# A GNN layer and its gate on one core: a node tile's stages spread over seven steps in place of four, and the gate's columns moved into another PSUM bank

## What was changed

Each tile's stages now lie over eight steps (lags 0 to 7) in place of five (lags 0 to 4). `pairx` is made one step ahead of `up`, the two halves of `up` half a step apart, `n1` and `turn_h` a step behind what they need or half of one, `n2` and `turn_x` likewise, the two halves of `lift` half a step apart, and `gate` after that. VectorE's layer norms are cut in two (`rows_in`, `rows_out`), with the making of the next one-hots between them, while GpSimd makes the roots; they serve tile t's first norm and tile t-2's second (before, t-1's). The gate's columns go to bank 4 beside `y`, and the hand-written ending becomes ordinary steps in which absent tiles are passed over.

```diff
--- before.py
+++ after.py
@@ -50,6 +50,8 @@
 BW = PLANES * W
 XGRP = 5
 XBATCH = -(-NT // STEP)
+
+DEPTH = 7
 
 
 def gnn_moe(nc, x, src, dst, dst_row, dst_at, sph_b, sph_a, rbf, fac, w_down, b_down, w_up0, b_up0, w_up1, w_uph,
@@ -287,28 +289,25 @@
             for b in range(whole * RING, PAIRS):
                 body(b // RING, b % RING)
 
-        def stages(eng, bucket, stage, ending):
-
-
-
-            def step(i, half, part=4):
-                loop = not isinstance(i, int)
-                for q in range(part):
-                    bucket(i, 4 * half + q)
-                    for lag, run in stage[q]:
-                        if loop or 0 <= 2 * i + half - lag < NT:
+        def stages(bucket, stage, loop):
+
+
+
+            def step(n_, i, half):
+                for q in range(4):
+                    if n_ is None or 4 * n_ + q < PAIRS:
+                        bucket(i, 4 * half + q)
+                    for lag, run, over in stage[q]:
+                        if n_ is None or 0 <= n_ - lag < NT + over:
                             run(2 * i + half - lag, (half - lag) % 2)
 
-            for n_ in range(4):
-                step(n_ // 2, n_ % 2)
-            with eng.Fori(2, (PAIRS - 1) // RING) as i:
-                step(i, 0)
-                step(i, 1)
-            for n_ in range((PAIRS - 1) // RING * 2, NT - 1):
-                step(n_ // 2, n_ % 2)
-            step((NT - 1) // 2, (NT - 1) % 2, part=PAIRS - 4 * (NT - 1))
-            for run, t in ending:
-                run(t, t % 2)
+            for n_ in range(DEPTH // 2 * 2 + 2):
+                step(n_, n_ // 2, n_ % 2)
+            with loop(DEPTH // 2 + 1, (NT - 1) // 2) as i:
+                step(None, i, 0)
+                step(None, i, 1)
+            for n_ in range((NT - 1) // 2 * 2, NT + DEPTH):
+                step(n_, n_ // 2, n_ % 2)
 
         def choose(eng, fused, apart):
 
@@ -482,7 +481,7 @@
                     spill_gather(c)
                 roots(2 * NT)
 
-            choose(gp, lambda: roots(NT + 1), general)
+            choose(gp, lambda: roots(NT + 2), general)
 
             gp.wait_ge(s["zfill_m"], 16)
             gp.wait_ge(s["tok_rdy"], 1)
@@ -532,7 +531,7 @@
             act.dma_start(srt.rearrange("(p a) r -> p (a r)", p=L).rearrange("p (n c) -> p n c", c=zcols),
                           zeros.unsqueeze(1).broadcast_to([L, ZREPS, zcols])).then_inc(s["zfill"], 16)
 
-            for n_, k in (("agg_sb", 1), ("up_sb", 2), ("sil_out", 2), ("th_sb", 1), ("tx_sb", 1),
+            for n_, k in (("agg_sb", 1), ("up_sb", 2), ("sil_out", 2), ("th_sb", 1), ("tx_sb", 2),
                           ("h_sb", 2), ("mt_sb", 2), ("mh_sb", 2)):
                 act.sem_inc(s[n_], k)
 
@@ -635,12 +634,8 @@
                 return run
 
             def fused():
-                stages(act, take_sums, (((1, squares(0)), (3, turned_x)), ((1, squares(1)), (2, turned_h)),
-                                        (), ((3, gelu(0)), (3, gelu(1)), (1, silu))),
-                       [(squares(0), NT - 1), (squares(1), NT - 1), (gelu(0), NT - 4), (gelu(1), NT - 4), (silu, NT - 2),
-                        (turned_x, NT - 3), (turned_h, NT - 2), (gelu(0), NT - 3), (gelu(1), NT - 3), (silu, NT - 1),
-                        (turned_x, NT - 2), (turned_h, NT - 1), (gelu(0), NT - 2), (gelu(1), NT - 2),
-                        (turned_x, NT - 1), (gelu(0), NT - 1), (gelu(1), NT - 1)])
+                stages(take_sums, (((2, squares(0), 0),), ((4, turned_h, 0), (6, gelu(0), 0)), ((2, squares(1), 0),),
+                                   ((3, silu, 0), (6, gelu(1), 0), (5, turned_x, 0))), act.Fori)
 
             def general():
                 act.wait_ge(s["sp_add"], TILES * PAIRS)
@@ -805,25 +800,25 @@
                     done.then_inc(s["up_ps"], 1)
                 return run
 
-            def n1(t, par, gates=3):
-
+            def n1(t, par):
                 pe.wait_ge(s["red_sb"], 2 * t + 2)
                 pe.wait_ge(s["n1_read"], t + 1)
-                pe.wait_ge(s["g_read"], t + 4 - gates)
                 for k in range(3):
                     done = nc.tensor.matmul(ps[3][:, 0:D], node[par][:, k, :, :, :].rearrange("p q h w -> p (q h w)"),
                                             wn1[:, k, :], start=(k == 0), stop=(k == 2))
                 done.then_inc(s["n1_ps"], 1)
 
 
-            def turn_h(t, par):
+            def turn_h(t, par, alone=0):
                 pe.wait_ge(s["sil_out"], t + 1 + 2)
-                pe.wait_ge(s["tx_sb"], t + 1)
+                pe.wait_ge(s["tx_sb"], t + 1 + alone)
                 turn(hs[par], 5).then_inc(s["th_ps"], 1)
 
-            def n2(t, par):
+
+            def n2(t, par, alone=0):
                 pe.wait_ge(s["th_sb"], t + 1 + 1)
                 pe.wait_ge(s["y_read"], t + 1)
+                pe.wait_ge(s["g_read"], t + 1 + 2 * alone)
                 for k in range(2):
                     done = nc.tensor.matmul(ps[4][:, 0:D], ht[par][:, k, :], wn2[:, k, :], start=(k == 0), stop=(k == 1))
                 done.then_inc(s["y_ps"], 1)
@@ -836,36 +831,29 @@
                                                 a[:, k, :], start=(k == 0), stop=(k == 1))
                 return done
 
-            def turn_x(t, par):
+            def turn_x(t, par, alone=0):
                 pe.wait_ge(s["xf_ready"], t + 1)
-                pe.wait_ge(s["th_sb"], t + 1 + 1)
+                pe.wait_ge(s["th_sb"], (min(t + 2, NT) if isinstance(t, int) else t + 2 - alone) + 1)
                 turn(xf[par], 5).then_inc(s["tx_ps"], 1)
 
             def lift(h):
                 def run(t, par):
-                    pe.wait_ge(s["tx_sb"], t + 1 + 1)
+                    pe.wait_ge(s["tx_sb"], t + 1 + 2)
                     pe.wait_ge(s["h_sb"], 2 * t + h + 1)
                     hidden(ps[6 + h], hx[par], h * HALF).then_inc(s["h_ps"], 1)
                 return run
 
-            def gate(t, par, ahead=2):
-
+            def gate(t, par, alone=0):
                 pe.wait_ge(s["h_sb"], 2 * t + 2 + 2)
-                pe.wait_ge(s["n1_read"], (min(t + ahead, NT - 1) if isinstance(t, int) else t + ahead) + 1 + 1)
+                pe.wait_ge(s["y_read"], (min(t + 2, NT) if isinstance(t, int) else t + 2 - alone) + 1)
                 pe.wait_ge(s["g_read"], t + 3)
                 for m in range(HID // L):
-                    done = nc.tensor.matmul(ps[3][:, 0:NE], hh[:, m, :], wgs[:, m, :], start=(m == 0), stop=(m == HID // L - 1))
+                    done = nc.tensor.matmul(ps[4][:, D:D + NE], hh[:, m, :], wgs[:, m, :], start=(m == 0), stop=(m == HID // L - 1))
                 done.then_inc(s["g_ps"], 1)
 
             def fused():
-                stages(pe, sums, (((1, up(0)), (3, turn_x), (4, gate)), ((1, up(1)), (2, turn_h)),
-                                  ((1, n1), (2, n2)), ((3, lift(0)), (3, lift(1)))),
-
-                       [(n1, NT - 2), (n2, NT - 3), (up(0), NT - 1), (up(1), NT - 1), (lift(0), NT - 4), (lift(1), NT - 4),
-                        (lambda t, par: n1(t, par, gates=4), NT - 1), (turn_x, NT - 3), (lambda t, par: gate(t, par, ahead=3), NT - 4),
-                        (turn_h, NT - 2), (n2, NT - 2), (lift(0), NT - 3), (lift(1), NT - 3),
-                        (turn_x, NT - 2), (gate, NT - 3), (turn_h, NT - 1), (n2, NT - 1), (lift(0), NT - 2), (lift(1), NT - 2),
-                        (turn_x, NT - 1), (gate, NT - 2), (lift(0), NT - 1), (lift(1), NT - 1), (gate, NT - 1)])
+                stages(sums, (((2, up(0), 0),), ((3, n1, 0), (4, turn_h, 0), (7, gate, 0), (6, lift(0), 0)),
+                              ((2, up(1), 0), (4, n2, 0)), ((6, lift(1), 0), (5, turn_x, 0))), pe.Fori)
 
 
             def spill_sums(c, q):
@@ -884,13 +872,13 @@
                 def tile(t, par):
                     up(0)(t, par)
                     up(1)(t, par)
-                    n1(t, par, gates=1)
-                    turn_h(t, par)
-                    n2(t, par)
-                    turn_x(t, par)
+                    n1(t, par)
+                    turn_h(t, par, alone=1)
+                    n2(t, par, alone=1)
+                    turn_x(t, par, alone=1)
                     lift(0)(t, par)
                     lift(1)(t, par)
-                    gate(t, par, ahead=0)
+                    gate(t, par, alone=1)
 
                 tiles(pe, NT, tile)
 
@@ -1207,13 +1195,16 @@
 
 
 
-            def layer_norms(n_, h, f):
+
+            def rows_in(n_, h, f, g=None):
                 sm, k = s["ln_v"], 3 * n_
                 if h:
                     t, par = h
                     dve.wait_ge(s["n1_ps"], t + 1 + 2)
                     dve.wait_ge(s["sil_out"], t + 1)
                     dve.tensor_tensor(u[par], ps[3][:, 0:D], bn1[:, :], ALU.add).then_inc(s["n1_read"], 1)
+                if g:
+                    take_g(*g)
                 if f:
                     t, par = f
                     row = res[:, bass.ds(t, 1), :].rearrange("p a d -> p (a d)")
```

(30 more changed lines are left out.)

## The program it belongs to

```python
# graph layer, x = layernorm(input)
_x = x @ W_down + b_down                                   # 3125 x 64
l0_pair = _x[j] * rbf_r * factor_r                         # per edge, 64
agg0 = segment_sum(l0_pair, i)                             # 64 per node
agg1 = segment_sum(l0_pair[:, None, :] * sph_v1, i)        # 3 x 64
aggh = segment_sum(l0_pair[:, None, :] * sph_v0, i)        # 5 x 64
l0_node = _x * agg0 @ W_up0 + b_up0
l1_node = sum(square(_x[:, None, :] * agg1 @ W_up1), axis=1)
lh_node = sum(square(_x[:, None, :] * aggh @ W_uph), axis=1)
h = silu(layernorm(concat(l0, l1, lh) @ W_n1 + b_n1) * ln_g + ln_b)
x = input + h @ W_n2 + b_n2 + x
# mixture, xf = layernorm(x)
H = gelu(xf @ W1 + b1)                                     # 1024 wide
probs = softmax(H @ Wg + bg); e = argmax(probs)
out = x + probs[e] * (H @ Wd[e] + bd[e])
```

## Baseline

| | before |
|---|---|
| runs, us | 1497.85, 1501.14, 1502.82 (median 1501.14) |
| profiled execution: its own time, span | 1501.18 us, 1499.4 us |
| busy over the span: PE, PEld, DVE, ACT, POOL | 891.7, 759.0, 635.2, 424.0, 498.7 us |
| granted TensorE clock, mean of the span | 0.719 of full |
| chain that ended last, by engine | PE 41%, POOL 26%, issue 18%, DVE 8%, DMA 4% |

### Profiler output for the unedited kernel

How to read it: one execution, slowest core, us unless ns; L and a number is a source line. 1 busy time by engine, 2 the same in 40 slices (tenths; PEclk the granted TensorE clock), 3 DMA queues, 4 the chain that set the end, 5 groups by cost and what they waited for, 6 DMA issues and landing times.

```text
span 1499.4 us, 22573 instructions
## 1 busy us (share of the span) xinstructions
PE 891.7 (59%) x6746; PEld 759.0 (51%) x6747; DVE 635.2 (42%) x1683; ACT 424.0 (28%) x982; POOL 498.7 (33%) x535
## 2 busy tenths in 40 slices
PE   1615222222223222107899999999999850999997
PEld 1614212222122221105677777777777750899986
DVE  7608445554445544406555455545555330111111
ACT  0122211222112221101344334424443420344431
POOL 0006777777777777750000000000000015111111
PEclk9997555555555555556777677767777765999999
DMA  9997233332333322593111111111110615111110
GB/s 334 300 266 236 92 111 119 118 110 91 109 119 119 111 90 79 113 178 104 44 43 49 42 41 40 46 42 43 39 46 6 225 41 190 35 53 51 52 49 26
DMA packets 112764, 149.97 MB, mean 100 GB/s; under 512 B 28498, under 2 KB 75304, under 8 KB 112470
## 3 DMA queue, kind: packets, MB, share of 16 engines
q1 hardware_dynamic: 65414, 88.38, 19.1%
q10 hardware_dynamic: 30608, 35.58, 9.3%
q0 software_dynamic: 16704, 25.54, 5.1%
HBM read 90.93 MB, written 59.15 MB: 100 GB/s over the span
## 4 chain that ended last, share of the span: by engine, by line
PE 41%; POOL 26%; issue 18%; DVE 8%; DMA 4%; POOLq 1%; ACT 1%; DVEq 1%; SPq 0%; ACTq 0%
POOL sorted_edges L459 25%; PE bank L835 8%; PE bank L927 6%; PE bank L803 6%; PE bank L791 5%; PE bank L814 4%; PE bank L857 4%; DMA pair_table_parts<-arena 3%; PE bank L691 2%; PE bank L828 2%; DVE work L1196 1%; POOL r L478 1%; PE bank L707 1%; POOLq L459 1%; POOL v L476 1%
## 5 line engine op out<-in xcount | busy, mean ns | idle before, releaser
L459 POOL DMA_INDIRECT sorted_edges<-work x416 | 415.7, 999 | 246.6 <-issue 246.6
L757 PE MATMUL bank<-arena 128*128 128x64 bf16 x1248 | 74.6, 239 | 332.9 <-DVE work L1117 148.5
L757 PEld LDWEIGHTS bank<-arena 128*128 128x128 bf16 x1248 | 69.0, 129 | 337.3 <-ACT arena L556 148.0
L835 PE MATMUL bank<-work,w_sb 128*128 128x128 f32 x1728 | 210.5, 282 | 4.7 <-ACT work L663 2.9
L835 PEld LDWEIGHTS bank<-work,w_sb 128*128 128x128 f32 x1728 | 205.8, 197 | 12.0 <-issue 6.8
L476 POOL TENSOR_SCALAR v<-mv 128x2 f32<-128x2 f32 x26 | 10.2, 394 | 509.5 <-DVE mv L1236 478.1
L791 PE MATMUL bank<-work,arena 128*64 128x144 f32 x1176 | 129.3, 373 | 54.0 <-DVE work L1181 51.7
L626 ACT ACTIVATE work<-bank,b1c 128x128 f32<-128x128 f32 x432 | 118.9, 379 | 139.0 <-PE bank L835 138.9
L791 PEld LDWEIGHTS bank<-work,arena 128*64 128x64 f32 x1176 | 94.5, 178 | 76.0 <-issue 72.4
L803 PE MATMUL bank<-work,wup 64*128 64x64 f32 (+2 forms) x300 | 96.5, 474 | 38.2 <-DVE work L1196 37.0
L1181 DVE TENSOR_TENSOR work<-arena 128x864 f32<-128x864 f32 x98 | 103.7, 1058 | 33.6 <-PE bank L791 28.2
(11 more groups left out here) (172 smaller groups left out, 1279.6 us busy)
## 6 DMA issues: line engine op xcount, KB each, us to landing
arena<-in_dst_row SPq DMA_DIRECT2D x52, 512.0 KB, 5.6
sorted_edges<-arena ACTq DMA_DIRECT2D x1, 21756.0 KB, 82.5
arena<-sorted_edges SPq DMA_DIRECT2D x98, 222.0 KB, 2.5
arena<-in_edge_attr SPq DMA_DIRECT2D x26, 512.0 KB
sorted_tokens<-zeros_m ACTq DMA_DIRECT2D x1, 8481.0 KB, 52.0
arena<-in_L_ffn_Wd SPq DMA_DIRECT2D x8, 1024.0 KB, 11.9
work<-sorted_tokens SPq DMA_DIRECT2D x29, 257.0 KB, 2.6
sorted_edges<-work POOLq DMA_INDIRECT x416
```

The lines of the kernel that those rows point to most:

```text
L459: gp.indirect_dma_start(out=srt[:, :], out_offset=bass.IndirectOffsetOnAxis(ap=posi[par][:, c:c + 1], axis=0), in_=rec[par][:, c, :], in_o ...
L757: done = nc.tensor.matmul(ps[5 + n % 2][:, t * P:(t + 1) * P], pick[n][:, t, :], xwin[n][:, j, :], start=(j == 0), stop=(j == 2))
L835: done = nc.tensor.matmul(out_[:, m * L:(m + 1) * L], w1_sb[:, k, (lo + m) * L:(lo + m + 1) * L], a[:, k, :], start=(k == 0), stop=(k == 1))
```

## Timing with the edit

Faster: a run takes 10.1% less time than it did.

The kernel after takes 1350.41 us (median of four runs, 1345.24 to 1353.12) against 1501.47 us before on the same chip: a ratio of 0.8993, interval 0.8959 to 0.9028, or 151 us less. The spans of the profiled executions differ by 148.0 us (1499.4 and 1351.4), all of it in the second part: that ran from 677.4 to 1233.9 us before and runs from 677.3 to 1085.6 us now.

What follows compares the result with a forecast made beforehand. The prediction took TensorE to bound the second part, at a mean granted clock of 0.75. From 1501 us it took 100 (4.2 us a step over 24 steps) and added 20 for the ending: about 1420 us, between 1385 and 1480.

Steps and rivals of the forecast that it cites:

- the clock's return: Second part's loop: mixing the stages wins back some 3 us of about 5.2 us a step lost at half speed.
- a longer ending: End of the second part, 60 us before: three more steps there, put at 20 us more.
- The wait's removal: TensorE's wait for VectorE's product before `up`'s first half goes, 1.2 us a step, the product being made a step ahead.
- The strongest way to the other side: Loop and ending: clock falls as often, split norms bring a microsecond's wait a step, ending paid fully; about 1520 us; slower 0.06.

## Afterwards

### Why the prediction had the way right and the size too small

The forecast was 1420 us in a range of 1385 to 1480; the kernel takes 1350.41 us where it took 1501.47 us.

- Main cause, shown: TensorE's clock. Before, a row of sums and `up` (products that use half of the array, 64 of 128) with the gate and a wait in it brought the clock from 2.4 down to 1.2 GHz once a step. The gate's 16 matmuls give 8 columns each and take about 2 us. The mean clock of the loop was 0.73 to 0.75; it is 1.00 now. With the same matmuls, TensorE's busy time in the second part went from 499 to 382 us, so about 117 of the 148 us between the two spans.
- That the gate's place decides it, and no wait is needed: with the old order of stages and the product for `up` a step ahead, TensorE was busy 100.00 of 100 us and the clock still 0.76, at 18.30 us a step against 21.33. With the gate alone moved, from the sums to in front of the hidden layer, the clock was 1.00 and the step 16.17 us, though TensorE waited 1.3 us a step and the gate's columns lay in the old bank. With 14 of the gate's 16 matmuls left out and the order kept, it was 1.00 too.
- The wait was the smaller part, but not nothing for the clock: a wait of 1.49 us forced into the new order brought the clock down in a part of the steps (0.86 on the mean of one 100 us window, 17.82 us a step). So before, the wait and the gate probably acted together; how much of the slow time was the wait's is not shown.
- The step of the prediction that failed is a term of its sum, the clock's return. The prediction priced the half speed at 5.2 us a step and took only 3 us of that as coming back, an estimate with no row behind it; all of it came. The mean step went from 21.33 to 14.65 us, 6.7 us less. Of these, 1.4 us are the wait for VectorE's product (22.9 us in 16 waits), where 1.2 us were forecast, and 5.3 us are the same matmuls at a higher clock. Over 24 steps that is 160 us, where 100 us were forecast.
- The other term, a longer ending, was about right in size: 20 us more were forecast for three more steps, and from the last sums to the end of the second part it is 22.9 us more (88.8 against 65.9 us). What the prediction did not count is that these stages are moved, not added: the ending runs 202 matmuls more and what lies before it 202 fewer. What lies before the ending is 171 us shorter, and 24 steps at 6.7 us give 160 of them; the other 11 us fit the emptier first steps. 171 less 22.9 gives the 148 us. The ending still costs: in the window from 1050 to 1100 us, in which it ends, the granted clock is 0.62 and TensorE is busy 22 us.
- The wait's removal was forecast rightly, for half the reason. The prediction gave it to the product being made a step ahead. Put back into the step of `up`, the product was ready in time all the same, 0.96 us before TensorE came to it, and the loop's step stayed 14.64 us. That VectorE runs ahead in the new order because the norms are cut in two, with one-hots made while GpSimd works, is likely but not shown by itself. In the old order the step ahead did remove the wait.
- The strongest way to the other side, a new wait from the cut norms and a clock as low as before, did not come: TensorE waited for nothing from 760 to 1000 us.
- Behind the clock and that wait stands a third effect that the prediction did not see. At the full clock the old order, with only the gate moved, meets two waits of 0.7 and 0.6 us (for the sums of the squares that follow `up`, and for the squares): 16.17 us a step, against 14.65 us and no wait with all of the change. The half-step spacing of those stages is the likely reason; no run spaces them alone.

### What to carry to other kernels

Where a profile shows TensorE busy but its granted clock below full, find the stretch in which it falls, and see what stands in it: here half-array sums, a gate of 8 columns a matmul, and a wait. Try moving one stage (here the gate) between dense ones first: it is a small edit, and here it brought the clock from 0.76 to 1.00. When such a stretch costs a known time at half speed, work out the sum for all of it coming back and for none; a part needs a reason of its own. A busy share near 100% is no sign that TensorE is at its limit: with before's order and no wait it was busy 100.00 of 100 us at a clock of 0.76.

### What the hardware showed

The clock fell while TensorE was busy without a gap that the profile shows (it models where a matmul ends): with before's order and no wait, 100.00 us busy in 100, at 0.76. The Trainium skill, "TensorE: Matmul & The Clock Gate", section "HAM oscillation — how this bites in real kernels", tells of a clock that falls in long waits for DMA. The same page of the Trainium skill, section "A second HAM failure mode: psum-queue depth-cycling", tells of another kernel, in which short idle times between groups of matmuls make the clock fall and rise. By either account the kernel without waits should have kept its clock; the measurement differs, and decides. The trace with the forced wait of 1.49 us is in keeping with the second section, as the clock fell behind that wait in some steps.

Nor did short waits always do it: with before's order and most of the gate left out, or with the gate moved, TensorE was idle 8 of 100 us, and the clock was 1.00.
